# Rows and ids of chunk 1 in tiles of their own, and 24 of its gathers ahead of the first unit

### Which function is being tuned?

```python
e = jnp.stack([tbl_0[ids[:, 0]], ..., tbl_38[ids[:, 38]]], axis=1)      # 1024 x 39 x 16
x0 = xk = e
for W in (f0, f1, f2):                                                   # f0: 39*39 x 128, others 128*39 x 128
    z = jnp.einsum('bfd,bgd->bfgd', x0, xk).reshape(b, f * g, d)
    xk = jnp.einsum('bpd,pm->bmd', z, W); outs.append(xk)
z = jnp.sum(jnp.concatenate(outs, axis=1), axis=-1)                      # 1024 x 384
h = jnp.concatenate([z, dense_ctx], axis=1)
h = jnp.maximum(h @ W_top1 + b_top1, 0.0)
h = jnp.maximum(h @ W_top2 + b_top2, 0.0)
y = h @ W_top3
```

### Which lines change?

The rows and ids of chunk 1 get tiles of their own, `emb_1` and `ids_1`, and semaphores of their own. The ids of chunk 1 are loaded right behind those of chunk 0. GpSimd waits for these ids alone before the gathers of chunk 1, and issues 24 of them (18 before) ahead of the first unit; the other 15 stand behind units 0 to 4 of chunk 0, 3 each. Stores and the copy of chunk 1 read `emb_1`. From chunk 2 on the gathers stand where they stood. Chunk 1 is straight code now, and the loop runs over chunks 2 to 5.

```diff
@@ -104,6 +104,7 @@
     DIAG_AT = ((22, 25, 28, 31), (75, 76, 77, 79), (101, 102, 104, 105), (142, 144, 147, 149))
     GATHERS_FROM = 10
     PER_UNIT = 3
+    BEFORE_FIRST = 24
     FIELDS_A_SPLIT = 3
     SPLITS = 1 + F // FIELDS_A_SPLIT
 
@@ -140,7 +141,9 @@
         own_shift = sb("own_shift", [R1, KK])
         keep = sb("keep", [R1, KK])
         ids_sb = sb("ids_sb", [P, F], mybir.dt.int32)
+        ids_1 = sb("ids_1", [P, F], mybir.dt.int32)
         emb = sb("emb", [P, F, D])
+        emb_1 = sb("emb_1", [P, F, D])
         emb_df = sb("emb_df", [P, D, F])
         dense_T = sb("dense_T", [DC, B])
         pair_a = sb("pair_a", [R1, N])
@@ -181,7 +184,9 @@
         top_in = sem("top_in")
         dense_in = sem("dense_in")
         ids_in = sem("ids_in")
+        ids_1_in = sem("ids_1_in")
         gathered = sem("gathered")
+        gathered_1 = sem("gathered_1")
         ident_ready = sem("ident_ready")
         setup_done = sem("setup_done")
         ones_set = sem("ones_set")
@@ -251,13 +256,25 @@
         def chunks(eng, body, end):
 
             body(0)
-            with eng.Fori(0, LASTC - 2) as before_c:
-                body(Linear(before_c, 1, 1))
+            body(1)
+            with eng.Fori(0, LASTC - 3) as before_c:
+                body(Linear(before_c, 1, 2))
             body(LASTC - 1)
             body(LASTC)
             if end:
                 end()
 
+        def rows_of(c):
+
+            return (emb_1, ids_1) if isinstance(c, int) and c == 1 else (emb, ids_sb)
+
+        def wait_gathered(eng, c):
+
+            if isinstance(c, int) and c == 1:
+                eng.wait_ge(gathered_1, 16 * F)
+            else:
+                eng.wait_ge(gathered, 16 * F if isinstance(c, int) and c == 0 else value(16 * F * c))
+
         def has_second_next(c):
             return isinstance(c, Linear) or c + 2 < CHUNKS
 
@@ -266,6 +283,7 @@
         @block.sync
         def _(sp):
             sp.dma_start(ids_sb[:], ids[0:P, :]).then_inc(ids_in, 16)
+            sp.dma_start(ids_1[:], ids[P:2 * P, :]).then_inc(ids_1_in, 16)
             sp.dma_start(f0_fg[:, 0:F, :], f0.rearrange("(f g) m -> f g m", g=F)).then_inc(filter1_copied, 16)
             sp.dma_start(f0_fg[:, F:2 * F, :], f0.rearrange("(f g) m -> f g m", g=F)).then_inc(filter1_copied, 16)
             sp.dma_start(f0_gf[:, 0:F, :], f0.rearrange("(f g) m -> g f m", g=F)).then_inc(filter1_copied, 16)
@@ -292,7 +310,7 @@
 
             def load_ids(c):
 
-                sp.wait_ge(gathered, value(16 * F * c))
+                wait_gathered(sp, 0 if isinstance(c, int) and c == 2 else c - 1)
                 sp.dma_start(ids_sb[:], AP(tensor=ids.tensor, offset=value(P * F * c),
                                            ap=[[F, P], [1, F]])).then_inc(ids_in, 16)
 
@@ -362,9 +380,8 @@
                              AP(tensor=x0_rows.tensor, offset=base,
                                 ap=[[F, P], [J * D * F, U // HALVES], [1, F]])).then_inc(x0R_in[h], 16)
 
-            sp.wait_ge(gathered, 16 * F)
+            wait_gathered(sp, 0)
             store_x0(0, 0)
-            load_ids(1)
             load_pair_a(0, 0)
             for part in range(len(PARTS)):
                 load_pair_b(0, 0, part)
@@ -378,7 +395,7 @@
                 for g in range(GRP):
                     if g == GRP - 2 and not (isinstance(c, int) and c == LASTC):
 
-                        sp.wait_ge(gathered, value(16 * F * (c + 2)))
+                        wait_gathered(sp, c + 1)
                         for of in range(GRP):
                             store_x0(c + 1, of)
                         if has_second_next(c):
@@ -404,19 +421,24 @@
 
             def gather_waits(c):
 
-                pool.wait_ge(ids_in, value(16 * (c + 1)))
-                if not (isinstance(c, int) and c == 0):
+                if isinstance(c, int) and c == 1:
+                    pool.wait_ge(ids_1_in, 16)
+                elif isinstance(c, int) and c == 0:
+                    pool.wait_ge(ids_in, 16)
+                else:
+                    pool.wait_ge(ids_in, value(16 * c))
 
                     for g in range(GRP):
                         for copy in range(2):
                             pool.wait_ge(x0_stored[g][copy], value(16 * c))
                     pool.wait_ge(emb_copied, value(c))
 
-            def gather(fields):
+            def gather(c, fields):
+                rows, index = rows_of(c)
                 for f in fields:
-                    pool.indirect_dma_start(emb[:, f, :], None, tables[f],
-                                            bass.IndirectOffsetOnAxis(ap=ids_sb[:, f:f + 1], axis=0)
-                                            ).then_inc(gathered, 16)
+                    pool.indirect_dma_start(rows[:, f, :], None, tables[f],
+                                            bass.IndirectOffsetOnAxis(ap=index[:, f:f + 1], axis=0)
+                                            ).then_inc(gathered_1 if isinstance(c, int) and c == 1 else gathered, 16)
 
             def join(c, g, u):
 
@@ -445,21 +467,23 @@
                                    ALU.add).then_inc(joined, 1)
 
             gather_waits(0)
-            gather(range(F))
+            gather(0, range(F))
 
             gather_waits(1)
-            gather(range(PER_UNIT * (U - GATHERS_FROM)))
+            gather(1, range(BEFORE_FIRST))
 
             def body(c):
                 for i in range(U):
                     join(c, i // UG, i % UG)
                     if i >= GATHERS_FROM:
-                        done, there = PER_UNIT * (i - GATHERS_FROM), has_second_next(c)
+                        of, done, there = c + 2, PER_UNIT * (i - GATHERS_FROM), has_second_next(c)
                     else:
-                        done = PER_UNIT * (U - GATHERS_FROM + i)
+                        of = c + 1
+                        first = isinstance(c, int) and c == 0
+                        done = PER_UNIT * i + (BEFORE_FIRST if first else PER_UNIT * (U - GATHERS_FROM))
                         there = not isinstance(c, int) or c < LASTC
                     if there:
-                        gather(range(min(done, F), min(done + PER_UNIT, F)))
+                        gather(of, range(min(done, F), min(done + PER_UNIT, F)))
 
             chunks(pool, body, None)
 
@@ -588,11 +612,11 @@
         def _(act):
             def rows_copy(c):
 
-                act.wait_ge(gathered, value(16 * F * (c + 1)))
+                wait_gathered(act, c)
                 if not (isinstance(c, int) and c == 0):
 
                     act.wait_ge(rows_stored, value(16 * c))
-                act.activation(emb_df[:].rearrange("p d f -> p f d"), emb[:], ACT.Copy).then_inc(emb_copied, 1)
+                act.activation(emb_df[:].rearrange("p d f -> p f d"), rows_of(c)[0][:], ACT.Copy).then_inc(emb_copied, 1)
 
             def rows_store(c):
 
```

More of the change, by code:

```diff
@@ L342, in store_x0 @@
                                     ap=[[D, P // GRP], [N, F], [1, D]]),
-                                 emb[P // GRP * g:P // GRP * (g + 1), :, :]).then_inc(x0_stored[g][copy], 16)
+                                 rows_of(c)[0][P // GRP * g:P // GRP * (g + 1), :, :]).then_inc(x0_stored[g][copy], 16)
             def load_x0R(c, h):
```

### What did one profiled run look like?

One profiled execution on the slowest core, in us unless ns is written; L12 is line 12 of the kernel. 1 busy time (PEld: TensorE's weight loads), 2 busy tenths in 40 slices (PEclk: granted clock), 3 DMA queues, 4 the chain that ended last, 5 costly groups with the idle time before them and its releaser, 6 DMA issues.

```text
span 1382.4 us, 25724 instructions
## 1 busy us (share of the span) xinstructions
PE 1272.5 (92%) x5816; PEld 1003.2 (73%) x5816; DVE 1180.9 (85%) x3485; ACT 861.1 (62%) x2765; POOL 1057.9 (77%) x958
## 2 busy tenths in 40 slices
PE   0088999999999999999999999999999999999997
PEld 0056677787768877787777877788777877788786
DVE  1278999978998899988999789988999799988981
ACT  1146677657765587657766577665875577665772
POOL 7368888886888868887788878888688876654571
PEclk9998999999999999999999999999999999999998
DMA  9541242113221132113212142111321231211000
GB/s 252 139 103 38 56 93 57 59 32 83 54 57 58 51 67 62 55 42 67 76 57 59 30 86 62 44 58 52 82 64 38 59 66 61 61 50 51 6 1 0
DMA packets 135638, 86.03 MB, mean 62 GB/s; under 512 B 107750, under 2 KB 116304, under 8 KB 135434
## 3 DMA queue, kind: packets, MB, share of 16 engines
q1 hardware_dynamic: 124360, 79.66, 21.0%
q0 software_dynamic: 9984, 2.58, 2.0%
q10 hardware_dynamic: 1168, 2.56, 0.5%
HBM read 77.09 MB, written 10.79 MB: 64 GB/s over the span
## 4 chain that ended last, share of the span: by engine, by line
PE 60%; DVE 13%; POOL 10%; issue 9%; ACT 4%; SPq 1%; DMA 1%; DVEq 1%; POOLq 0%; ACTq 0%
PE p_y L854 14%; PE p_y L856 13%; PE p_y L855 13%; DVE sum_y L557 10%; POOL emb L417 6%; PE p_top L771 5%; PE p_cross L760 3%; PE p_x L832 3%; PE p_x L833 3%; PE p_x L834 3%; ACT scaled_y L632 2%; DVE prod L508 2%; POOL scaled_y L431 1%; POOL scaled_y L435 1%; PE p_top L795 1%
## 5 line engine op out<-in xcount | busy, mean ns | idle before, releaser
L632 ACT ACTIVATE scaled_y<-p_y,x0R 128x128 f32<-128x128 f32 x2048 | 583.0, 377 | 235.0 <-PE p_y L856 189.8
L557 DVE SCALAR_TENSOR_TENSOR sum_y<-p_y,x0R,sum_y 128x128 f32<-128x128 f32 x2432 | 670.5, 338 | 50.9 <-PE p_y L856 50.0
L854 PE MATMUL p_y<-w_high,x_high 128*128 128x512 f32 (+1 forms) x1280 | 552.6, 432 | 32.8 <-DVE sum_y L557 19.7
L856 PE MATMUL p_y<-w_high,x_low 128*128 128x512 f32 (+1 forms) x1280 | 498.5, 389 | 0.0
L855 PE MATMUL p_y<-w_low,x_high 128*128 128x512 f32 (+1 forms) x1280 | 498.4, 389 | 0.0
L417 POOL DMA_INDIRECT emb<-in_tbl,ids_sb x312 | 327.6, 1050 | 112.4 <-issue 71.6
L854 PEld LDWEIGHTS p_y<-w_high,x_high 128*128 128x128 f32 x1280 | 241.4, 189 | 143.7 <-DVE sum_y L557 74.8
L856 PEld LDWEIGHTS p_y<-w_high,x_low 128*128 128x128 f32 x1280 | 241.0, 188 | 52.1
L855 PEld LDWEIGHTS p_y<-w_low,x_high 128*128 128x128 f32 x1280 | 242.6, 190 | 44.4
L610 ACT ACTIVATE prod_high<-prod 117x512 fp32r<-117x512 f32 x224 | 143.5, 640 | 209.9 <-DVE prod L508 204.8
L435 POOL TENSOR_TENSOR scaled_y<-scaled_y,sum_y 128x512 f32<-128x512 f32 x128 | 194.8, 1522 | 43.9 <-DVE sum_y L557 35.6
(11 more groups left out here) (50 smaller groups left out, 720.6 us busy)
## 6 DMA issues: line engine op xcount, KB each, us to landing
pair_b<-x_twice SPq DMA_DIRECT2D x64, 702.0 KB
pair_a<-x_twice SPq DMA_DIRECT2D x32, 234.0 KB
pair_b<-x_twice SPq DMA_DIRECT2D x32, 234.0 KB
emb<-in_tbl,ids_sb POOLq DMA_INDIRECT x312
x_twice<-emb SPq DMA_DIRECT2D x64, 78.0 KB, 3.7
x_rows<-emb_df ACTq DMA_DIRECT2D x8, 312.0 KB, 3.3
x0R<-x_rows SPq DMA_DIRECT2D x16, 156.0 KB, 5.6
f_fg<-in_L_rec_f SPq DMA_DIRECT2D x2, 760.5 KB
```

The costliest lines, as they stand in the source:

```text
L557: dve.scalar_tensor_tensor(sum_y[:, u % 2, i, :], p_y[k % YBANKS][:, i * P:(i + 1) * P], x0R[:, UG * g + u, f:f + 1], scaled_y[:, u % 2, 0 ...
L632: last = act.activation(scaled_y[:, u % 2, a, i, :], p_y[k % YBANKS][:, i * P:(i + 1) * P], ACT.Copy, scale=x0R[:, UG * g + u, BF * b + i: ...
L854: pe.matmul(bank, x1_high[:, g % 2, columns], high, start=True, stop=False)
L856: pe.matmul(bank, x1_low[:, g % 2, columns], high, start=False, stop=True).then_inc(y_ready, 1)
```

### What were the times without the change?

| | before |
|---|---|
| median of 3 runs | 1380.43 us (1376.57 to 1381.34) |
| the profiled execution, its own time | 1384.25 us |
| its span in the trace | 1382.4 us |
| TensorE busy | 1272.5 us, 92% |
| VectorE busy | 1180.9 us, 85% |
| GpSimd busy | 1057.9 us, 77% |
| ScalarE busy | 861.1 us, 62% |
| gathers `emb<-in_tbl,ids_sb` on GpSimd, 312 | 327.6 us busy, 1050 ns each; 112.4 us idle ahead of them |

### What was predicted before the run?

The prediction took TensorE to bound full chunks and GpSimd the start of chunk 0. From 1380.43 us it took 13.2 + 2.3 - 1.5, about 14 us, giving 1366 us, range 1360 to 1374.

### Did it help?

Run time stayed within half a per cent, down by 0.29%.

| | before | changed |
|---|---|---|
| median of 20 runs each | 1382.4 us (1376.57 to 1385.67) | 1378.87 us (1374.67 to 1382.37) |
| ratio of the two | | 0.9971, 95% interval 0.9960 to 0.9982 |
| span of the profiled execution | 1382.4 us | 1377.5 us |

The kernel is faster by 0.3%, 3.5 us, where 14 were forecast. The forecast's starting value was the median of three runs, 1380.43 us; with twenty runs it is 1382.4.

What follows compares the result with a forecast made beforehand.

Steps and rivals of the forecast that it cites:

- three terms for chunk 0: Start of chunk 0: 13.2 us from earlier joins, plus 2.3 for fewer gathers, minus 1.5 for added traffic, about 14 us.
- nothing changes from chunk 2 on and the lead is kept to the end: Chunk 2 onward: work unchanged and TensorE almost without slack, so the lead of about 14 us should last.
- a case to which the forecast gave a chance of 0.05: Whole kernel: the changed time lies within 0.3% of the time before, chance 0.05.
- Unit 0 joined 13.2 us earlier: Chunk 0, unit 0: without GpSimd's wait for the stores, its joins end at about 92.5 us instead of 105.7.
- 1.5 us for the gathers beside the stores and loads of group 0: Start of chunk 0: a charge of 1.5 us for 24 gathers running while group 0's stores and pair loads travel.
- 2 to 3 us for six gathers fewer behind units 5 and 6: Chunk 0, units 5 and 6: GpSimd loses six gathers, 7.5 us of its work, worth 2 to 3 us more.
- The idle of 6.8 us and the low clock are gone: TensorE in the 20 us after 100 us: the idle of 6.8 us and the granted clock of 0.74 disappear.

### Why was the prediction wrong?

It said 1366 us, from a sum of three terms for chunk 0 and the step that nothing changes from chunk 2 on and the lead is kept to the end. The step that failed is that last one, and the terms for unit 0 were also mis-sized. The kernel did become faster, but by 0.3%, a case to which the forecast gave a chance of 0.05, and only because the 10.5 us won in chunk 0 were more than the loop cost; no rival in the forecast named that cost. Of the 12.9 us between 1366 and the measured 1378.87, 2.0 are the starting value (1380.43 us from three runs, 1382.4 from twenty).

**The lead was not kept: this is the main cause.** Chunk 0 ended 10.5 us earlier, and 7.7 us were lost at the three back-jumps of the loop over chunks 2 to 5 (the jumps from its end to its start). The forecast compared what the engines do in a chunk, and found it the same. It did not ask where the code lies. Making chunk 1 straight code moved TensorE's loop by 1478 instructions, and from then on TensorE's instructions were fetched again in every pass (27 packets in q8, the DMA queue that brings them, between 540 and 1030 us, none before), with 2.6 to 3.0 us of standing at each jump and the clock at 0.53 to 0.59 for some 7 us behind it. With 58 idle instructions ahead of TensorE's first product, which put the loop back to its old place within a block of 256 instructions, the changed kernel took 1371.81 us, and q8 had no packet again while the loop repeated; with chunk 1 back in the loop, 1373.58 us. The kernel before with chunk 1 made straight code, and nothing else, took 1388.97 us against 1382.03, and with 150 idle instructions ahead of TensorE's first product, and nothing else, 1385.73.

The Trainium skill, "Runtime: NRT & Kernel Launch", section "Instruction fetch mechanics", says that TensorE has 128 KiB of instruction memory, 2048 instructions, refilled in blocks of 16 KiB, and that a taken branch to code outside the current window of pages forces a fetch before execution can go on. The packets of 16,384 bytes and the waits of 2.6 to 3.0 us, at the start of each of which a packet of q8 starts, agree. The same section gives the window as two lines of 16 KiB with sequential prefetch; for TensorE the trace differs and decides: the kernel before repeats a body of 1690 instructions, more than six blocks, without a single fetch in q8 from 395 to 1040 us.

That the body stays in place when it touches one block fewer is argued, not shown. The starts of the packets support it. In the straight code of chunk 0, q8 starts a packet when the trace of the kernel before has counted 169, 441, 692, 956 and 1209 instructions of TensorE, 169 to 188 beyond a multiple of 256 (169 to 209 in the first five packets of the other kernels). If the blocks end there (an estimate), the body touches seven blocks in the kernel before (count 1251 to 2941) and with the 58 idle instructions (2787 to 4477), and eight in the changed kernel (2729 to 4419) and with the 150 (1401 to 3091). For the changed kernel this hangs on some ten instructions, less than the spread of these counts, and only three places within a block were tried.

**Unit 0 joined 13.2 us earlier.** It was 9.8: the joins ended at 95.94 us, not at 92.5. The forecast took the times of the inputs from the old trace, where VectorE's last sum of unit 0 ended at 89.88 us; it ended at 92.89, and the last three joins took 3.0 us instead of 2.6.

**1.5 us for the gathers beside the stores and loads of group 0.** That is the term that was too small, and it looked at the wrong group. The pairs of group 0 came on time (first product of VectorE at 61.60 us, 61.49 before). The `pair_a` of group 1 came late: VectorE took it up at 83.15 instead of 79.58 us, and its first sum of unit 0 stands behind that product, at 83.77 instead of 81.43. That is 2.3 of the 3.0 us; two later products of VectorE took 1.02 us instead of 0.68 and make up the rest. Not all of the 2.3 us needs the late `pair_a`: TensorE also began layer 2 at 79.71 instead of 78.51 us, after slower products of layer 1 (0.63 us until 77, where before they were down to 0.40 from about 72). That the new gathers hold up `pair_a` was only argued. With the same 24 gathers and the 58 idle instructions `pair_a` was taken up at 81.38 us, so its time differs by 1.8 us between kernels that are alike up to there; with only 18 gathers ahead it was 83.37 us; and a run without the first 18 was not made.

**2 to 3 us for six gathers fewer behind units 5 and 6.** The size was right. With 18 gathers ahead instead of 24, chunk 0 took about 2.2 us more from unit 0's joins on. In the change itself the lead over the kernel before fell from 9.8 us at unit 0 to 8.2 at unit 3, which the sum did not have, and stood at 10.5 at the end of the chunk. So with the loop's cost taken away the change is worth about 10 us (1371.81 against 1382.03), not 14.

**The idle of 6.8 us and the low clock are gone.** So it was: from 100 to 120 us TensorE was busy for 19.05 us at full clock, against 13.22 at 0.74.

### What carries over to other kernels?

Whoever moves a chunk out of a loop, or adds code ahead of one, should look at the back-jumps in the new trace: a wait for "issue" (one for which the profile shows no cause) on the engine that sets the pace, and packets in an instruction queue while the loop repeats. If they are new, a few dozen idle instructions ahead of the loop, or the chunk put back into it, can give back more than the change itself brings (here 7 us against 3.5). And a stretch that is identical in both programs is only shown to cost the same when both are timed chunk by chunk.

### What did the runs show of the hardware?

- TensorE repeated a loop body of 1690 instructions for four passes without fetching any of it through q8, and with the body moved by 150 or by 1478 instructions fetched it in every pass. A shift by 58 instructions switched this off again.
- A jump to instructions that were not there cost TensorE 2.5 to 3.1 us of standing in all ten cases seen; in all ten a packet of q8 starts within 0.2 us of where the standing begins. Where the granted clock then fell for 6.8 us (the three jumps of the changed kernel) a chunk took 2.3 to 2.9 us longer than in the kernel before; where it fell for 3.4 us (six jumps) 0 to 1 us longer, and at the one jump without a fall 1.7 us longer.
- VectorE stood for 2.1 to 2.4 us, waiting for nothing that the profile shows, at every back-jump of every kernel (24 cases), and not where the changed kernel goes on from chunk 1 to chunk 2 in straight code. That it too fetches its instructions there was not isolated.
